# Reordering the opening of the first expert slots: copies, key products and down products

**Profile.** How to read it: one execution, slowest core, us unless ns; L and a number is a source line. 1 busy time by engine, 2 the same in 40 slices (tenths; PEclk the granted TensorE clock), 3 DMA queues, 4 the chain that set the end, 5 groups by cost and what they waited for, 6 DMA issues and landing times.

```text
span 724.5 us, 14583 instructions
## 1 busy us (share of the span) xinstructions
PE 702.9 (97%) x4990; PEld 566.8 (78%) x4991; DVE 442.5 (61%) x788; ACT 364.9 (50%) x819; POOL 299.6 (41%) x443
## 2 busy tenths in 40 slices
PE   7999899999899999999999999999999999999997
PEld 6888643445677788988899988888688888888886
DVE  6888578555998744554444554445666656666565
ACT  4888446775677645455454455455533332323233
POOL 3242465784798484121312212320343433444340
PEclk9999999999999999999999999999999999999999
DMA  8980021103100010101111010100033343343321
GB/s 281 418 357 2 24 71 47 44 30 103 30 16 24 3 37 22 38 24 36 27 52 36 22 36 22 65 3 20 23 107 107 117 126 105 101 123 112 120 80 59
DMA packets 22669, 55.63 MB, mean 77 GB/s; under 512 B 3408, under 2 KB 11216, under 8 KB 21600
## 3 DMA queue, kind: packets, MB, share of 16 engines
q1 hardware_dynamic: 21856, 52.93, 22.2%
q0 software_dynamic: 768, 2.10, 0.9%
HBM read 50.23 MB, written 4.78 MB: 76 GB/s over the span
## 4 chain that ended last, share of the span: by engine, by line
PE 83%; DVE 6%; ACT 5%; POOL 2%; issue 2%; DMA 1%; ACTq 0%; SPq 0%; DVEq 0%; POOLq 0%
PE PS L357 17%; PE PS L359 17%; PE PS L358 17%; PE PS L1920 7%; PE PS L1543 5%; PE PS L1568 2%; PE PS L476 2%; PE PS L482 2%; PE PS L522 2%; PE PS L513 2%; PE PS L1926 2%; PE PS L535 2%; POOL Z L864 1%; DVE x_mx L882 1%; ACT x_probT L691 1%
## 5 line engine op out<-in xcount | busy, mean ns | idle before, releaser
L1306 ACT ACTIVATE hhh<-hh 128x512 fp32r<-128x512 f32 x50 | 31.6, 632 | 103.7 <-DVE hh L1328 94.7
L357 PE MATMUL PS<-tTh,wh 128*128 128x512 f32 x200 | 78.4, 392 | 0.8 <-DVE tTl L681 0.5
L359 PE MATMUL PS<-tTh,wl 128*128 128x512 f32 x200 | 77.9, 389 | 0.0
L358 PE MATMUL PS<-tTl,wh 128*128 128x512 f32 x200 | 77.8, 389 | 0.0
L681 DVE TENSOR_TENSOR hhl<-hh,hhh 128x512 fp32r<-128x512 f32 x50 | 52.4, 1048 | 35.4 <-ACT hhh L1306 35.4
L2131 POOL CAST ah<-araw 128x512 fp32r<-128x512 f32 (+1 forms) x32 | 16.2, 506 | 134.5 <-PE PS L359 134.5
L1394 POOL CAST wh<-wraw 128x512 fp32r<-128x512 f32 (+1 forms) x50 | 26.1, 522 | 108.6 <-PE PS L359 108.6
L2029 ACT ACTIVATE sm<-sm,nmx 128x128 f32<-128x128 f32 x128 | 49.7, 391 | 37.8 <-DVE nmx L2092 37.8
L681 DVE TENSOR_TENSOR oTl<-PS,oTh 128x512 fp32r<-128x512 f32 x32 | 22.1, 692 | 71.6 <-ACT oTh L2023 71.6
L1396 POOL TENSOR_TENSOR wl<-wraw,wh 128x512 fp32r<-128x512 f32 (+1 forms) x50 | 58.0, 1161 | 8.4 <-POOL wh L1394 7.9
L1324 DVE TENSOR_TENSOR act_s<-act_s,PS 128x512 f32<-128x512 f32 x44 | 30.3, 688 | 38.4 <-PE PS L359 38.4
(11 more groups left out here) (288 smaller groups left out, 1995.4 us busy)
## 6 DMA issues: line engine op xcount, KB each, us to landing
WE<-moe SPq DMA_DIRECT2D x8, 1536.0 KB, 18.3
wraw<-moe SPq DMA_DIRECT2D x25, 384.0 KB, 3.0
araw<-attn SPq DMA_DIRECT2D x16, 384.0 KB, 3.1
cwb<-cw_d SPq DMA_DIRECT2D x20, 256.0 KB, 3.9
WX<-wx SPq DMA_DIRECT2D x4, 512.0 KB, 7.2
avraw<-attn_v SPq DMA_DIRECT2D x8, 256.0 KB, 3.1
cwb<-cw_d SPq DMA_DIRECT2D x4, 448.0 KB, 3.5
cwb<-cw_d SPq DMA_DIRECT2D x4, 384.0 KB, 3.4
```

The costliest lines, as they stand in the source:

```text
L357: nc.tensor.matmul(out, wh_, xh_, start=first, stop=False, **kw)
L358: nc.tensor.matmul(out, wh_, xl_, start=False, stop=False, **kw)
L359: return nc.tensor.matmul(out, wl_, xh_, start=False, stop=last, **kw)
L1306: nc.scalar.activation(hhh[half][:, :], hh[half][:, :], ACT.Copy).then_inc(s.hi_done, 1)
```

**Timings so far.**

- time, median of 3 runs: 726.77 us (725.82 to 726.80)
- the profiled execution's own time: 726.16 us
- its span: 724.5 us
- TensorE busy: 702.9 us (97%)
- VectorE, ScalarE, GpSimd busy: 442.5, 364.9, 299.6 us
- slot 0's gate products start: 101.51 us
- slot 2's gate products start: 116.38 us

**Reference program.**

```python
def _L0_ffn_ref(hidden_states, router_w, gate_w, up_w, down_w):
    x = hidden_states.reshape(-1, hidden_shape[-1])
    route = jax.nn.sigmoid(x @ router_w)
    max_ind = jnp.argmax(route, axis=1)
    max_prob = jnp.take_along_axis(route, max_ind[:, None], axis=1)
    out = jnp.zeros_like(x)
    for e in range(num_experts):
        mask = (max_ind == e)[:, None]
        h = jax.nn.silu(x @ gate_w[e]) * (x @ up_w[e])
        out = out + jnp.where(mask, h @ down_w[e], 0.0)
    out = out * max_prob
    return out.reshape(hidden_shape)
...
# second cross attention: keys and values of the same context
k_img = rms_norm(linear(ctx_img, k_img_w, k_img_b), norm_k_img_w)
v_img = linear(ctx_img, v_img_w, v_img_b)
```

**Patch.**

1. TensorE: the fourth key product (i = 3) goes to PSUM bank 4 instead of bank 1, and the first four wait for no evacuation. In slot 0 the sixth key product (i = 5) comes behind the transposes of slot 1's rows instead of ahead of them. The down products of slot 0 move from the end of slot 0 to the end of slot 1, as in every later slot. The transposes of slot 0's hidden values, which write bank 4, wait until the fourth keys and values are out.
2. ScalarE: a Silu on a small tile follows the router's Exp. One register load instead of five comes ahead of the first gate copy. In slot 0, slot 1's rows are copied ahead of the second up copy instead of behind it.
3. VectorE: the gate copies and the up copy of slot 0 come ahead of the first evacuation. The squares of the fourth keys come after slot 0's product and the fifth evacuation. The output rows of slot 0 are copied in slot 1.

```diff
-                after(pe, s.kv_free, 2 * i - 4 if i < MOST else 0)
+                after(pe, s.kv_free, 2 * i - 4 if CTX <= i < MOST else 0)
...
                     keys_values(4)
+                    pe.wait_ge(s.kv_free, 2 * CTX)
                     turn_hidden(0)
+                    columns(1, 1)
                     keys_values(5)
-                    columns(1, 1)
-                    down(0, 0)
-
-                    pe.wait_ge(s.kv_free, 8)
                     return
...
-                if not is_second(j):
-                    down(j - 1, 1 - par, (lambda: turn_hidden(SLOTS - 1)) if is_last(j) else None)
+                down(j - 1, 1 - par, (lambda: turn_hidden(SLOTS - 1)) if is_last(j) else None)
...
+            nc.scalar.activation(warm[:, 2:3], mhalf[:, 2:3], ACT.Silu)
...
                     hidden_columns(0)
+                    columns(1, 1)
                     part_copy(nc.scalar, es[1], 1, 2, s.up_copied)
-                    columns(1, 1)
...
-            es = [part_expert(act, 0, q) for q in (3, 2)]
+            e3 = part_expert(act, 0, 3)
+            part_copy(nc.scalar, e3, 0, 3, s.gate3_copied)
+            e2 = part_expert(act, 0, 2)
+            columns(0, 0)
+            part_copy(nc.scalar, e3, 1, 3, s.up_copied)
+            part_copy(nc.scalar, e2, 1, 2, s.up_copied)
             es1 = [part_expert(act, 1, q) for q in range(1, PARTS)]
-            part_copy(nc.scalar, es[0], 0, 3, s.gate3_copied)
-            columns(0, 0)
-            part_copy(nc.scalar, es[0], 1, 3, s.up_copied)
-            part_copy(nc.scalar, es[1], 1, 2, s.up_copied)
...
-            return PS[:, (1, 7, 3)[i % 3] if i < MOST else 4 + i - MOST, :]
+            return PS[:, (1, 7, 3, 4, 7, 3)[i] if i < MOST else 4 + i - MOST, :]
...
                 if is_first(j):
                     part_copy(v, es0[0], 2, 1, s.down_copied)
-                    keys_values(4, MOST)
-                    output_rows(0, 0, 0)
+                    evacuate(4)
+                    squares(3)
+                    squares(4)
+                    evacuate(5)
+                    squares(5, True)
                     normalise_keys(dve, 0, MOST // 2, 1)
                     return
                 if is_second(j):
+                    output_rows(0, 0, 0)
                     normalise_keys(dve, MOST // 2, MOST, 1)
...
-            keys_values(0, 1, False)
             dve.wait_ge(s.w_in, 16 * E0)
             for q, e in enumerate(es0):
                 part_copy(v, e, 0, q + 1, s.gate_copied)
             part_copy(v, es0[0], 1, 1, s.up_copied)
-            keys_values(1, 4, False)
+            for i in range(CTX - 1):
+                evacuate(i)
+                squares(i)
+            evacuate(CTX - 1)
             slots(dve, tile)
```

More of the change, by code:

```diff
@@ L1753, in ffn_dve, with evacuate, squares @@
             v.tensor_copy(ex[:, :], exf[:, :]).then_inc(s.experts_done, 1)
[L1755 to L1767, removed]
+            def evacuate(i):
+                b = KEYS[i]
+                dve.wait_ge(s.kv_done, i + 1)
+                v.tensor_tensor(K1[:, b, :], kv_bank(i)[:, 0:D], vec("bk1"), ALU.add).then_inc(s.kv_free, 1)
+                v.tensor_tensor(V1[:, b, :, 0:XD], kv_bank(i)[:, D:2 * D].rearrange("p (h d) -> p h d", d=XD),
+                                vec("bv1").rearrange("p (h d) -> p h d", d=XD), ALU.add).then_inc(s.kv_free, 1)
+            def squares(i, last=False):
+                dve.wait_ge(s.kv_free, 2 * i + 1)
+                m = mean_square(K1[:, KEYS[i], :], kjunk[:, :], kms8[:, i:i + 1])
+                if last:
                     m.then_inc(s.kms_done, 1)
+                else:
+                    ch.link(m)
             def output_rows(j, par, stores):
@@ L1811, in ffn_dve @@
             dve.wait_ge(s.kms_done, 1)
-            keys_values(MOST, B)
+            for i in range(MOST, B):
+                evacuate(i)
+                squares(i, i == B - 1)
         def gather(b):
```

**Forecast.** TensorE was taken to bound the kernel, slot 2's start carrying any change to the end; half a microsecond won in front, then idle time, put slot 2 1.1 us later: 727.9 us, range 726.5 to 729.2.

**Effect.** The kernel needs nearly the same time, 0.19% more.

The changed kernel took 727.78 us (median of 22 runs, 726.12 to 729.60), the kernel before 726.48 us beside it (22 runs). The ratio is 1.0019, 95% interval 1.0011 to 1.0026: 1.3 us slower, by the interval 0.8 to 1.9. The profiled execution took 728.41 us, with a span of 726.7 us.

A forecast was written before the change was run, and what follows sets the result against it.

The forecast's parts named there:

- The loss of 1.1 us that was summed up: Start of slot 2's gate products on TensorE: near 117.5 us instead of 116.38, 1.1 us later, carried to the end.
- the sum: TensorE from the load at 109.18 us: transposes, sixth key product 1.9, slot 1's and slot 0's products; slot 2 near 117.5.
- The gain at the front, half a microsecond: Slot 0's gate products start about 101.0 us instead of 101.51, then the gain is lost a few steps later.
- the load stands behind the scatter on GpSimd: Load for slot 1's transposes still lands at 109.18 us, scatter untouched, so TensorE idles from about 107.0 to 109.2.
- VectorE's chain as long as TensorE's: Ahead of slot 2: sixth product at 111.5 us, evacuation, squares, power, normalisations 1.28, gate copies 1.93; ends about 117.2.
- The strongest way to a clear slowdown: Normalisations and gate copies stretch beside GpSimd's copies, slot 2 held until about 118.3 us: 728.7 us; slower, chance 0.38.
- The rival for a faster kernel: Slot 1's rows land early, TensorE never waits, slot 2 starts near 115.3 us: 725.7 us; faster, chance 0.10.
- The early load of ScalarE's table: ScalarE's table load, moved early, was said to lie off the path that sets slot 2; no size given.

**Why the prediction was right, and where it was not.**

**The main cause.** The kernel became slower because the sixth key product stands behind the transposes of slot 1's rows, and these wait for a load that comes after the scatter of the sorted tokens. TensorE idles there for 2.06 us in the changed kernel's profile. With that one product put ahead of the transposes again, and everything else of the change kept, the time was 725.81 us, 0.9993 of the kernel before, against 1.0019 for the change. TensorE's new order alone, on the kernel before, gave 1.0013; the rest of the change alone 0.9999. The size of the loss is less sure than its cause: when the changed kernel was run again, 11 times, its median was 726.49 us beside 726.61 for the kernel before, a ratio of 1.0006 (0.9995 to 1.0018), and its mean was 0.7 us above.

**The time, 727.9 us forecast.** 727.78 us was measured, within the range. The loss of 1.1 us that was summed up and the 1.3 us that were measured are close, but partly by luck: the load came sooner than the sum had it, and TensorE's clock, which the sum left out, took time in some executions, as the next points show.

**The gain at the front, half a microsecond.** It came, and was larger: counted from the tokens' positions, which open the scatter and slot 0, slot 0's gate products started 0.79 us sooner. It was swallowed, as forecast: with TensorE's old order and the rest of the change kept, the kernel took 726.03 us, the time of before. The reason given for it was only half right. The prediction named the fourth key product's wait for an evacuation and the gate copies behind the first evacuation. The fourth key product did start 0.26 us sooner after the positions (5.03 instead of 5.29), but before, VectorE's gate copies had ended at 100.86 us, ahead of that product's end. What TensorE then waited for was ScalarE's copy of slot 0's rows:

```profile
101.51 0.61 PE L1543 MATMUL PS<-WE,xsT 128*32 x1 [0.42 <-ACT xsT L1632]
```

In the chain of waits of the kernel before, ScalarE's register loads (96.74 to 99.93 us) and its first gate copy stand ahead of that copy. The change moves four of the five register loads behind that gate copy; no run moves them alone.

**The step that failed: the load stands behind the scatter on GpSimd, "which the change does not touch".** No line of GpSimd's was changed, but its time was. GpSimd issued the eight scatters in 10.21 us from the first to the end of the last (96.86 to 107.07 us), before in 10.72 (94.95 to 105.67), so the rows came 0.5 us sooner after the positions. With TensorE's order alone changed the issues took 10.71 us, with the other parts alone 10.21, so it is among those other parts; which of them, no run shows. Two of the eight issues account for it, the fourth and the seventh. These are their rows and ScalarE's table load beside the seventh, first before, then the two issues after:

```profile
99.03 1.34 POOL L1824 DMA_INDIRECT xs_d<-FX,pos  x1 [0.30 <-issue]
...
103.25 1.16 POOL L1824 DMA_INDIRECT xs_d<-FX,pos  x1 [0.30 <-issue]
...
103.28 1.28 ACT L1644 ACT_TABLE_LOAD   x1
...
100.94 1.01 POOL L1831 DMA_INDIRECT xs_d<-FX,pos  x1 [0.30 <-issue]
...
104.84 0.96 POOL L1831 DMA_INDIRECT xs_d<-FX,pos  x1 [0.30 <-PE PS L1543]
```

The change took the table load away from there; that it had lengthened the seventh issue is not shown. From the load on the sum held: 8.3 us up to slot 2 were forecast, and 8.30 were measured (110.61 to 118.91). So the 1.1 us later that was forecast for slot 2 came to 0.62 in the profile.

**What the sum left out: TensorE's clock.** The sum took 1.9 us for the sixth key product, whatever stood ahead of it. In one profile of the changed kernel the granted clock fell to 0.50 behind 2.14 us of idle time. The sixth key product took 3.21 us, and slot 2 started 1.77 us later than in the profile that kept the full clock there. 14 of 33 executions of the changed kernel took over 728.1 us; with products of zeros in the wait it was one of 23. If all of the 14 paid those 1.77 us, that would be 0.75 us on average (an estimate: 14/33 of 1.77), and with the 0.4 to 0.6 us that the later start costs it would make up the 1.3 us. But this is an upper estimate. Two of the 14 were profiled: one shows the loss in this place (728.53 us), the other kept the full clock here and had lost its time ahead of the tokens' positions (728.41 us). So what the clock costs on average stays open. The Trainium skill (TensorE: Matmul & The Clock Gate, section "What's actually happening") says that the monitor behind the gate runs free of the kernel, so that one kernel is caught differently from run to run; the traces agree in that one profile shows the fall behind 2.14 us of idle time and another does not behind 2.06.

**VectorE's chain as long as TensorE's.** It was forecast to end about 23.4 us after the positions and ended at 22.98. The strongest way to a clear slowdown was seen in normalisations and gate copies that stretch beside GpSimd's copies. The normalisations did stretch, from 1.28 to 2.04 us, but the gate copies shrank from 1.93 to 1.28, so that slowdown did not come. It is this chain that releases slot 2 in the end, 0.12 us behind TensorE (118.70 and 118.58 us): it waits 0.78 us for the sixth product. The prediction had TensorE end last, by 0.3 us.

**The rival for a faster kernel: rows that land early, 725.7 us.** This was wrong as a mechanism. With slot 1's rows loaded ahead of the scatter (slot 1 then works on other rows) TensorE did not wait for them. Yet slot 2 started 23.29 us after the positions, where 21.5 had been forecast and the change has 23.19, and the time was 727.04 us. VectorE's gate copies now came last, and they took 2.13 us beside GpSimd's copies, which had been released sooner. With three normalisations moved behind slot 1's product as well, slot 2 started at 20.96 us, but slot 3 at 29.10 where it was 29.06 before, and the time was 726.79 us. So VectorE's chain held slot 2 in the one order and slot 3 in the other; other orders of its work were not run.

**The early load of ScalarE's table** was rightly held to cost nothing on the path: it stayed in the kernel with the sixth key product put back (725.81 us) and in the one with all of TensorE's order put back (726.03).

**What to carry to other kernels.**

Where an engine waits for a transfer, keep behind the issue and ahead of the wait some work that needs nothing of it; moving the consumer of the transfer forward in the program does not make the transfer come sooner, and the filler that now stands behind it delays its own consumers. Before hoping for a gain, ask which other engine's chain ends within a microsecond of the one that is shortened: here it was VectorE's, and where slot 1's rows came early it took back the gain in slot 2 or one slot later. When times fall into two groups, compare counts or means of the groups and look for a profile of each; a median jumps between them.

**What the hardware showed that was not expected.**

- 2.1 us of idle time of TensorE were followed by the granted clock of 0.50 in one profile (2.14 us, sixth product 3.21 us) and not in another (2.06 us, 1.72 us). In the kernel with slot 1's rows loaded ahead of the scatter, 16 gate products behind 2.32 us of idle time took 3.35 us instead of 1.92, at a granted clock of 0.50; with three normalisations moved as well, 16 of them behind 2.04 us took 3.42.
- VectorE's copy of 128x1024 float32 took 3.62 us while GpSimd's three copies ran (107.07 to 110.07 us), and ended 0.55 us after them; alone it takes about 0.65 (two in 1.28). The Trainium skill (SBUF — State Buffer, section "SBUF: two separate sides") says that VectorE, in such copies, and GpSimd share one port pair as an exclusive lock, so that the loser blocks fully instead of sharing; the trace agrees in that one copy lasted through all three of GpSimd's, though its record begins 0.07 us ahead of them.
